# Scores from fp32 rows at four partition offsets instead of stacked bf16 parts, in a fused attention and FFN kernel

## The chip, the cores and the metric

The kernel runs on all 8 cores of one Trainium2 chip. Each core takes one of the 8 sequences of the batch; nothing is exchanged. The metric is the time of the slowest core in microseconds (us). Engines are named as in the profile: PE is TensorE (PEld its loads of the stationary operand), DVE is VectorE, ACT is ScalarE, POOL is GpSimd, SP is SyncE. PSUM has eight banks of 512 fp32 columns.

## The reference, cut to what matters

```python
q = (x @ Wq)                      # x: [8, 256, 256]; 16 heads of 16; per core one x of [256, 256]
c_kv = x @ Wkv_down               # [256, 64]
k, v = c_kv @ Wk_up, c_kv @ Wv_up
q[..., 4:], k[..., 4:] = rope(q[..., 4:]), rope(k[..., 4:])      # 12 of each head's 16 columns
scores = where(causal, -inf, (q @ k.T) * 0.25)                   # per head [256, 256]
x = layernorm(x + softmax(scores) @ v)
g, u = x @ Wg.T, x @ Wu.T         # Wg, Wu: [1024, 256], Wd: [256, 1024]: (int - 128) * scale
x = layernorm(x + (silu(g) * u) @ Wd.T)
```

All in float32.

## The kernel before, in words

The program is written by hand, one queue of instructions per engine, ordered by semaphores; what stands first in a queue is done first. Tokens lie on partitions in two tiles of 128 (`t`). The sixteen heads are worked on in four groups of four (`g`) or eight units of two (`u`).

1. **Projections** (L658 to L676) leave q, k and v in PSUM. DVE multiplies by cosines and sines (`rotate`, L419) and POOL or DVE adds the two products (L261, L462). PE runs ten matmuls of zeros meanwhile (`keep_warm(WARM_ROPE, 3)`, L790).
2. **Splitting.** Scores have to be of fp32 quality, and the kernel feeds PE with bf16. q and k are split into three bf16 parts each (`first_part`, `after_first`, `second_part`, `last_part`), and six slots of 16 columns per head are laid out in `parts`, some of them copies (`repeat` L436, `second_slots` L335, L471 to L476), so that a contraction over 96 rows gives six products of parts. ACT, DVE and POOL share this.
3. **Turning.** `turn(g)` (L678) transposes the 96 columns of each head, 80 transposes in bf16, and ACT (`move_q`, L330) and DVE (`move_k`, L478) copy them into `stack_t`.
4. **Scores for the maxima.** `scores(step)` (L700), twelve steps, writes a causal mask by an identity matmul and adds q times k per head with queries on partitions. Only the needed three of four blocks are computed. `maxima(step)` (L482) takes the row maxima on DVE. `split_maxima` (L492) splits them into three bf16 parts, `turn_maxima` (L743) turns these, and they are copied as twelve more rows below q (`move_maxima` L364, L539 to L543), against rows of minus ones below k that `pick` (L236, L315, L451) supplies.
5. **Scores turned, less the maximum.** `scores_t(u)` (L727), eight units, computes the same scores with keys on partitions over 108 rows, `exponential(u)` (L354) makes the weights `pex`, and POOL zeroes what is not causal (L278) for seven units; the last is masked by PE (L739).
6. **Weighing.** `weigh(g)` (L753) multiplies by v with a column of ones, in fp32, with four heads at four offsets of the output partitions. The result is copied (`move_output`), turned (`turn_output`, L773) and divided; first layer norm (L572 to L579).
7. **Weights of the FFN** come in as integers; POOL converts them (`to_high`, L242) and flags any wide ones (`flag`, L250), PE sums the flags (`sum_weights`, L780), and a branch takes the plain FFN where there are none, as here.
8. **FFN and second layer norm** (L840 to L895, L613 to L645). Before it PE runs nine matmuls of zeros (`WARM_NORM`) and then transposes the normalised x.

Of the kernel before, what the change touches and what calls it, by code (L numbers as in the profile page):

```python
# [7 lines left out]
ALU = mybir.AluOpType  # L8
# [10 lines left out]
P = 128  # L19
# [23 lines left out]
Q_SLOTS, Q_SECOND = (0, 0, 1, 2), 1  # L43
K_SLOTS, K_SECOND = (2, 0, 1, 0), 2
SLOTS = len(Q_SLOTS)
SLOT = [[slots.index(part) for part in range(3)] for slots in (Q_SLOTS, K_SLOTS)]
AGAIN = [SLOTS - 1 - slots[::-1].index(0) for slots in (Q_SLOTS, K_SLOTS)]
ROWS = HD * (SLOTS + 2)


GH = 4
# [3 lines left out]
STEPS = 3 * GROUPS  # L55
S_BANKS = (0, 1, 2, 0, 1, 2, 0, 1, 2, 0, 1, 0)
TCOL = S + P


MAX_ROWS = 3 * GH  # L60

# [7 lines left out]
WARM_START, WARM_ROPE, WARM_NORM, WARM_TURN = 5, 10, 9, 3  # L69


def build(nc, x_tok, x_t, wq, wkv_down, wkv_up, rope_t, gate_w, up_w, down_w, gate_s, up_s, down_s, out):
    with ExitStack() as ctx:
# [3 lines left out]
        def sem(name):  # L77
# [19 lines left out]
        maskb = sb("maskb", [P, GH, P], BF16)  # L97
        maskb_t = sb("maskb_t", [P, TT, P], BF16)
        pick = sb("pick", [P, GH, P])
# [6 lines left out]
        rot = [sb(f"rot{a}", [P, TT, HEADS, HD]) for a in range(2)]  # L106
        swp = [sb(f"swp{a}", [P, TT, HEADS, ROPE]) for a in range(2)]
        rest = [sb(f"rest{a}", [P, TT, HEADS, HD]) for a in range(2)]
        parts = [sb(f"parts{a}", [P, TT, HEADS, SLOTS + 2, HD], BF16) for a in range(2)]
        stack_t = [sb(f"stack_t{a}", [ROWS + MAX_ROWS, HEADS, S], BF16) for a in range(2)]  # L110
        v_aug = sb("v_aug", [P, TT, HEADS, VW])
        mx = sb("mx", [P, TT, HEADS])
        mx_parts = sb("mx_parts", [P, GROUPS, TT, 3, GH], BF16)
        mx_rest = sb("mx_rest", [P, TT, GH])
        pex = [sb(f"pex{u}", [P, UH, 2 * S]) for u in range(UNITS)]
        o_sb = sb("o_sb", [P, 2, S])
# [26 lines left out]
        pair = [ctx.enter_context(nc.psum_tensor(f"pair{n}", [P, UH, 512], F32)) for n in range(2)]  # L143
        bank = [ctx.enter_context(nc.psum_tensor(f"bank{n}", [P, 512], F32)) for n in range(4)]
        ps_qk = [[pair[t][:, a, 0:E] for t in range(TT)] for a in range(2)]
        ps_v = bank[2][:].rearrange("p (t n) -> p t n", t=TT)
        ps_c = bank[3][0:LAT, 0:S]
        ps_tr = [[pair[n][:, a, :].bitcast(BF16)[0:ROWS, :].rearrange("p (h t) -> p h t", h=GH) for a in range(2)]
                 for n in range(2)]
        ps_s = [bank[n][:] for n in S_BANKS]  # L150
        ps_t = [pair[n][:, :, 0:TCOL] for n in range(2)]

        ps_o, ps_x = zip(*((bank[n][:, 0:S], bank[n][:, S:S + TT * P].rearrange("p (t h w) -> p t h w", t=TT, h=GH))
                           for n in (2, 1, 0, 2)))
        ps_m = bank[3][ROWS:ROWS + MAX_ROWS, 0:S]
        ps_wide = bank[3][0:1, 0:FLAG]
        ps_x1 = [bank[n][:, 0:KE * P].rearrange("p (k t) -> p k t", k=KE) for n in (3, 2)]
        ps_g = [pair[n][:, 0, 0:S] for n in range(2)]
        ps_u = [pair[n][:, 1, 0:S] for n in range(2)]
        ps_y = [bank[n][:, 0:E] for n in range(2)]  # L160
# [4 lines left out]
        zeroed, consts, warm_set, ones_set, ones_ready, pick_ready = (  # L165
            sem("zeroed"), sem("consts"), sem("warm_set"), sem("ones_set"), sem("ones_ready"), sem("pick_ready"))
        c_done, q_done, k_done, v_done = sem("c_done"), sem("q_done"), sem("k_done"), sem("v_done")
        c_ready, v_ready = sem("c_ready"), sem("v_ready")
        turned = [sem("q_turned"), sem("k_turned")]
        second_one, second_rest = ([sem(f"{a}_second_{of}") for a in "qk"] for of in ("one", "rest"))  # L170
        repeated = [sem("q_repeated"), sem("k_repeated")]

        rot_ready, part0, rest0, part1, part2 = ([[sem(f"{a}{t}_{name}") for t in range(TT)] for a in "qk"]
                                                 for name in ("rot", "part0", "rest", "part1", "part2"))
        max_rows, tr_done, tr_moved = sem("max_rows"), sem("tr_done"), [sem("q_moved"), sem("k_moved")]
        s_done, reduced, max_part0, max_part1, max_split = (
            sem("s_done"), sem("reduced"), sem("max_part0"), sem("max_part1"), sem("max_split"))
        mt_done, mt_ready, t_done, exp_done = sem("mt_done"), sem("mt_ready"), sem("t_done"), sem("exp_done")
# [40 lines left out]
        def _(pool):  # L219
# [4 lines left out]
            pool.memset(pick[:], 0.0).then_inc(zeroed, 1)  # L224
            pool.memset(maskb_t[:], 0.0).then_inc(zeroed, 1)
            pool.memset(mhalf[:], -0.5)
            pool.wait_ge(zeroed, 5)
            for m in (identb, ident):
# [3 lines left out]
                               pattern=[[0, GH], [-1, P]], channel_multiplier=1).then_inc(consts, 1)  # L232
            for part in range(3):
                if part:
                    pool.wait_ge(pick_ready, part)
                pool.affine_select(out=pick[:], in_=pick[:], compare_op=ALU.not_equal, fill=-1.0,  # L236
                                   base=-ROWS - part * GH, pattern=[[-1, GH], [0, P]], channel_multiplier=1)\
                    .then_inc(pick_ready, 1)
# [19 lines left out]
            for a, t in ((0, 0), (0, 1), (1, 0)):  # L258
                r = rot[a][:, t, :, NOPE:]
                pool.wait_ge(turned[a], 2 * (t + 1))  # L260
                pool.tensor_tensor(r, r, swp[a][:, t], ALU.add).then_inc(rot_ready[a][t], 1)  # L261
# [669 lines left out]
```

## Time and profile before

| | |
|---|---|
| median of 3 runs | 68.81 us (68.67 to 69.12) |
| the profiled execution | 69.76 us |
| its span, slowest core (7) | 68.0 us |
| spans of the other cores | 63.6 to 67.5 us |
| PE busy | 56.0 us (82%) |
| DVE busy | 44.3 us (65%) |
| ACT busy | 32.9 us (48%) |
| POOL busy | 28.1 us (41%) |

The profiled execution took 1.76 us more than the span of its slowest core, which is counted from the first to the last recorded instruction. It is 0.95 us above the median. Busy shares are means over stages of different kinds; a PE that streams at half its clock counts as busy, so the granted clock of a stretch has to be read beside its busy time. One fp32 matmul leaves two records of PE in the trace, one bf16 matmul or one transpose leaves one.

### The profile page before, as it was taken

How to read it: one execution, taken by the hardware profiler on the slowest of the kernel's cores; microseconds unless marked ns; L12 is line 12 of the kernel's file. 1: busy time of each engine (PE TensorE's matmuls, PEld its weight loads, DVE VectorE, ACT ScalarE, POOL GpSimd, SP SyncE). 2: the span in 40 equal slices, each digit the busy share in tenths (PEclk: the TensorE clock that was granted, in tenths of full speed). 3: DMA queues.
4: the chain of work that ended last, by engine and by line, in shares of the span. 5: the costliest groups of instructions: out<-in, count | busy, mean ns of one | idle time of the engine just before them, and what ended most of it. 6: DMA issues, size and time to landing. Idle time of an engine off the chain costs nothing.

```text
span 68.0 us, 1135 instructions; the slowest of 8 cores (63.6 to 68.0 us)
## 1 busy us (share of the span) xinstructions
PE 56.0 (82%) x397; PEld 37.2 (55%) x397; DVE 44.3 (65%) x115; ACT 32.9 (48%) x59; POOL 28.1 (41%) x49
## 2 busy tenths in 40 slices
PE   2947999996869999998999799999929999995000
PEld 1221866543425689965656366434619999993000
DVE  2005345999999339499999795994403888639820
ACT  0702912665080071589879878771323777510000
POOL 6885023489999960000495566904000000000510
PEclk9999999999755555699999999999999999999985
DMA  0668999999400000000000000000000000000021
GB/s 0 178 163 178 256 361 284 331 330 296 145 3 0 0 0 10 0 0 0 0 0 5 0 10 0 0 0 0 10 0 10 5 0 0 0 0 0 0 93 66
DMA packets 3751, 4.65 MB, mean 68 GB/s; under 512 B 992, under 2 KB 3168, under 8 KB 3744
## 3 DMA queue, kind: packets, MB, share of 16 engines
q1 hardware_dynamic: 3200, 4.23, 21.2%
q10 hardware_dynamic: 544, 0.33, 1.7%
q8 instruction: 4, 0.07, 0.4%
q14 instruction: 3, 0.02, 0.1%
HBM read 4.30 MB, written 0.26 MB: 67 GB/s over the span
## 4 chain that ended last, share of the span: by engine, by line
PE 47%; DVE 27%; DMA 8%; issue 6%; POOL 5%; ACT 1%; POOLq 1%; ACTq 1%
PE pair L852 12%; PE pair L694 11%; DMA wq_sb<-wq 8%; DVE mx L490 7%; PE bank L863 6%; PE pair L666 6%; PE bank L652 4%; DVE parts L444 3%; DVE rest L433 3%; POOL w_low L254 3%; DVE mx_rest L500 2%; PE bank L784 2%; DVE parts L440 2%; DVE mx_parts L496 2%; PE pair L672 1%
## 5 line engine op out<-in xcount | busy, mean ns | idle before, releaser
L694 PE MATMUL pair<-identb,parts 128*96 128x128 bf16 (+1 forms) x80 | 11.6, 279 | 1.4 <-DVE parts L444 1.4
L694 PEld LDWEIGHTS pair<-identb,parts 128*96 128x96 bf16 (+1 forms) x80 | 8.1, 147 | 5.2 <-DVE parts L444 1.7
L278 POOL TENSOR_SCALAR_AFFINE_SELECT pex<-pex 128x512 f32<-128x512 f32 x7 | 4.4, 635 | 11.0 <-ACT pex L356 11.0
L652 PE MATMUL bank<-warm 128*128 128x512 bf16 x27 | 7.6, 426 | 1.2 <-DVE warm L412 1.2
L291 POOL TENSOR_TENSOR rstd<-veps,mhalf 128x1 f32<-128x1 f32 x2 | 1.2, 596 | 17.0 <-DVE veps L629 17.0
L332 ACT ACTIVATE stack_t<-pair 96x1024 bf16<-96x1024 bf16 x4 | 4.1, 1020 | 8.1 <-PE pair L694 8.1
L490 DVE TENSOR_REDUCE mx<-bank 128x2 f32<-128x512 f32 (+1 forms) x12 | 7.6, 684 | 0.2 <-PE bank L716 0.2
L852 PE MATMUL pair<-x1t_high,w_high 128*128 128x256 f32 x32 | 6.5, 286 | 1.3 <-issue 1.3
L254 POOL TENSOR_SCALAR w_low<-raw 128x512 fp32r<-128x512 uint32 x12 | 7.3, 628 | 0.0
L247 POOL TENSOR_SCALAR w_high<-raw 128x1024 fp32r<-128x1024 int32 x6 | 7.0, 1185 | 0.0
L606 DVE SCALAR_TENSOR_TENSOR hf<-pair,us_sb,sg 128x256 f32<-128x256 f32 x8 | 3.9, 484 | 4.4 <-PE pair L852 2.7
L356 ACT ACTIVATE pex<-pair 128x768 f32<-128x768 f32 x8 | 6.2, 809 | 1.0 <-PE pair L736 0.9
L852 PE MATMUL pair<-x1t_low,w_high 128*128 128x256 f32 x32 | 6.5, 286 | 0.0
L405 ACT ACTIVATE sg<-pair,gs_sb 128x256 f32<-128x256 f32 x8 | 3.8, 475 | 4.6 <-PE pair L852 4.6
L852 PEld LDWEIGHTS pair<-x1t_high,w_high 128*128 128x128 f32 x32 | 5.0, 191 | 1.8 <-issue 1.4
L652 PEld LDWEIGHTS bank<-warm 128*128 128x128 bf16 x27 | 2.6, 105 | 4.7 <-DVE warm L412 1.2
L852 PEld LDWEIGHTS pair<-x1t_low,w_high 128*128 128x128 f32 x32 | 5.0, 192 | 0.2 <-DVE x1t_low L583 0.2
L451 DVE CAST stack_t<-pick 12x1024 bf16<-12x1024 f32 x2 | 1.5, 776 | 4.5 <-POOL pick L236 4.5
L480 DVE COPY stack_t<-pair 96x1024 bf16<-96x1024 bf16 x3 | 2.1, 686 | 3.3 <-PE pair L694 3.3
L666 PE MATMUL pair<-wq_sb,xt_sb 128*128 128x256 f32 x8 | 3.8, 651 | 0.5 <-DMA wq_sb<-wq 0.5
L784 PE MATMUL bank<-w_low,ones 128*1 128x512 f32 x12 | 4.0, 415 | 0.1
L261 POOL TENSOR_TENSOR rot<-rot,swp 128x192 f32<-128x192 f32 x3 | 1.8, 586 | 5.0 <-DVE rot L427 5.0
(100 smaller groups left out, 118.2 us busy)
## 6 DMA issues: line engine op xcount, KB each, us to landing
raw<-gate_w SPq DMA_DIRECT2D x1, 1024.0 KB, 9.3
raw<-up_w SPq DMA_DIRECT2D x1, 1024.0 KB, 11.9
raw<-down_w SPq DMA_DIRECT2D x1, 1024.0 KB, 14.7
xt_sb<-x_t SPq DMA_DIRECT2D x1, 256.0 KB, 3.3
wq_sb<-wq ACTq DMA_DIRECT2D x1, 256.0 KB, 5.5
res<-x_tok SPq DMA_DIRECT2D x1, 256.0 KB, 14.9
out<-z SPq DMA_DIRECT2D x2, 128.0 KB, 2.0
wkv_sb<-wkv_up SPq DMA_DIRECT2D x1, 128.0 KB, 5.7
```

What stands on the lines that cost most here:

```text
L247: pool.tensor_scalar(high[w][:, cols], raw[:, w, cols], -ZERO_POINT, 1.0, ALU.add, ALU.mult)\
L254: pool.tensor_scalar(wide[n], raw[:, w, part * FLAG:(part + 1) * FLAG].bitcast(U32), THRESHOLD, 1.0, ALU.add, ALU.mult).then_inc(flagged, 1)
L278: pool.affine_select(out=blocks, in_=blocks, compare_op=ALU.is_ge, fill=0.0, base=0, pattern=[[0, UH * TT], [1, P]], channel_multiplier=-1 ...
L332: act.activation(stack_t[0][0:ROWS, g * GH:(g + 1) * GH, :], ps_tr[g % 2][0], ACT.Copy)\
L356: act.activation(pex[u][:, :, 0:TCOL], ps_t[u % 2], ACT.Exp, scale=SCORE_SCALE).then_inc(exp_done, 1)
L490: dve.tensor_reduce(to, by_head, AXIS.X, ALU.max).then_inc(reduced, 1)
L652: pe.matmul(bank[at][:], warm[:, 0:P], warm[:], start=True, stop=True)
L666: op = pe.matmul(ps_qk[0][t], xt_sb[:, k, t * P:(t + 1) * P], wq_sb[:, k, :], start=(k == 0), stop=(k == KE - 1))
L694: op = pe.transpose(ps_tr[g % 2][a][row:row + HD * n, h, t * P:(t + 1) * P], parts[a][:, t, g * GH + h, first:first + n, :].rearrange("p s ...
L784: op = pe.matmul(ps_wide, ones[:], wide[n], start=(n == 0), stop=(n == FLAGS - 1), skip_group_check=True)
L852: op = pe.matmul(ps[f % 2], w[wp][:, k, f * P:(f + 1) * P], x1t[xp][:, k, :], start=(m == 0), stop=(m == len(todo) - 1))
L863: op = pe.matmul(ps_y[t], hid[xp][:, f, t * P:(t + 1) * P], w_down[wp][:, f, :], start=(f == 0 and m == 0), stop=(f == KF - 1 and m == len ...
```

## The change

q and k stay fp32. `stack[a]` holds each head in a lane of 32 columns: 16 of q or k, then for q a column of zeros that receives the negated maximum and for k a column of ones. One fp32 transpose of 128 columns turns four heads at once, and they land at partition offsets 0, 32, 64 and 96. `scores(u)` now works on two heads in two PSUM banks: two masks, two fp32 matmuls of 128 columns, two of 256. The two heads stand at different partition offsets. The negated maxima are written by the reduction itself into the seventeenth column of q, a second turn of q (`turn_less`, two transposes per group) brings them along as a row, and `scores_t(u)` contracts 17 rows. POOL masks five units instead of seven and PE three instead of one; `WARM_NORM` is 6 instead of 9; the flags are summed in one place near the end.

```diff
-Q_SLOTS, Q_SECOND = (0, 0, 1, 2), 1
-K_SLOTS, K_SECOND = (2, 0, 1, 0), 2
...
-S_BANKS = (0, 1, 2, 0, 1, 2, 0, 1, 2, 0, 1, 0)
+LANES = 32
+ROWS = HD + 1
+POOL_MASKED = 5
-WARM_START, WARM_ROPE, WARM_NORM, WARM_TURN = 5, 10, 9, 3
+WARM_START, WARM_ROPE, WARM_NORM, WARM_TURN = 5, 10, 6, 3
...
+        stack = [sb(f"stack{a}", [P, TT, HEADS, LANES]) for a in range(2)]
+        stack_t = [sb(f"stack_t{a}", [P, GROUPS, S]) for a in range(2)]
+        less_t = sb("less_t", [P, GROUPS, S])
+        o_sb = sb("o_sb", [P, GROUPS, S])
...
+        front = [ctx.enter_context(nc.psum_tensor(f"front{n}", [P, UH, 512], F32)) for n in range(2)]
+        back = [ctx.enter_context(nc.psum_tensor(f"back{n}", [P, UH, 512], F32)) for n in range(2)]
...
+            move(0, 0)
+            move(0, 1)
+            move(1, 0)
+            for g in range(GROUPS):
+                move_less(g)
+                for u in range(UH * g, UH * (g + 1)):
+                    exponential(u)
...
+            dve.memset(stack[0][:], 0.0).then_inc(stack_set, 1)
+            dve.memset(stack[1][:], 1.0).then_inc(stack_set, 1)
...
+            for t in range(TT):
+                rotate(1, t)
+                r = stack[1][:, t, :, NOPE:HD]
+                dve.wait_ge(turned[1], 2 * (t + 1))
+                dve.tensor_tensor(r, r, swp[1][:, t], ALU.add).then_inc(rot_ready[1][t], 1)
+            dve.wait_ge(tr_done[1][1], 1)
+            dve.tensor_copy(stack_t[1][:, 2:4, :], ps_turned[1][1]).then_inc(tr_moved[1][1], 1)
+            def maxima(u):
+                dve.wait_ge(s_done, u + 1)
+                of, ps = slice(UH * u, UH * (u + 1)), front[u % 2]
+                dve.tensor_reduce(stack[0][:, 0, of, HD], ps[:, :, 0:P], AXIS.X, ALU.max, negate=True)\
+                   .then_inc(reduced, 1)
+                dve.tensor_reduce(stack[0][:, 1, of, HD], ps[:, :, P:TCOL], AXIS.X, ALU.max, negate=True)\
+                   .then_inc(reduced, 1)
...
+            def turn(a, half):
+                if half == 1:
+                    pe.wait_ge(v_ready, 1)
+                for t in range(TT):
+                    if half == 0:
+                        pe.wait_ge(rot_ready[a][t], 1)
+                    for g in range(2):
+                        first = (2 * half + g) * GH
+                        op = pe.transpose(ps_turned[a][half][:, g, t * P:(t + 1) * P],
+                                          stack[a][:, t, first:first + GH, :].rearrange("p h w -> p (h w)"), ident[:])
+                op.then_inc(tr_done[a][half], 1)
+            def rows_of(h):
+                return slice(h % GH * LANES, h % GH * LANES + HD)
+            def scores(u):
+                g = u // UH
+                if u % 4 == 0:
+                    for a in range(2):
+                        pe.wait_ge(tr_moved[a][u // 4], 1)
+                if u >= 2:
+                    pe.wait_ge(reduced, 2 * (u - 1))
+                heads = range(UH * u, UH * (u + 1))
+                for h in heads:
+                    ps = front[u % 2][:, h % UH, 0:2 * S].rearrange("p (b n) -> p b n", b=2)[:, :, 0:P]
+                    pe.matmul(ps, identb[:], maskb[:], start=True, stop=False, skip_group_check=True)
+                for h in heads:
+                    q, k, ps = stack_t[0][rows_of(h), g, :], stack_t[1][rows_of(h), g, :], front[u % 2][:, h % UH, :]
+                    pe.matmul(ps[:, 0:P], q[:, 0:P], k[:, 0:P], start=False, stop=True, skip_group_check=True)
+                for h in heads:
+                    q, k, ps = stack_t[0][rows_of(h), g, :], stack_t[1][rows_of(h), g, :], front[u % 2][:, h % UH, :]
+                    op = pe.matmul(ps[:, P:TCOL], q[:, P:S], k, start=False, stop=True, skip_group_check=True)
+                op.then_inc(s_done, 1)
+            def turn_less(g):
+                pe.wait_ge(reduced, 4 * (g + 1))
+                if g >= 1:
+                    pe.wait_ge(exp_done, UH * g - 1)
+                for t in range(TT):
+                    op = pe.transpose(ps_less[:, t, :],
+                                      stack[0][:, t, g * GH:(g + 1) * GH, :].rearrange("p h w -> p (h w)"), ident[:])
+                op.then_inc(less_done, 1)
...
+                for h in heads:
+                    q, k, ps = less_t[rows_less(h), g, :], stack_t[1][rows_less(h), g, :], back[u % 2][:, h % UH, :]
+                    pe.matmul(ps[:, 0:S], k[:, 0:P], q, start=True, stop=False, skip_group_check=True)
...
             turn_output(2)
-            sum_weights(6, 7)
+            pe.wait_ge(ones_ready, 1)
+            sum_weights(0, 4)
             turn_output(3)
-            sum_weights(7, FLAGS)
+            sum_weights(4, FLAGS)
```

**How instructions move on PE, around the first scores.** In the rows, `parts` and `pair` are the bf16 parts and their PSUM banks, `stack` the fp32 lanes, `back` and `front` the PSUM banks of after, 128x256 the shape written. Before, from the zeros before the turning to the first scores (32 rows of two shapes in turn are cut to the first two):

```order
L652 MATMUL bank<-warm 128x512 x10
L694 MATMUL pair<-identb,parts 64x128
L694 MATMUL pair<-identb,parts 32x128
...
L694 MATMUL pair<-identb,parts 96x128 x16
L712 MATMUL bank<-maskb,identb 128x512
L716 MATMUL bank<-stack_t 128x128 x4
L719 MATMUL bank<-maskb,identb 128x2x128
L723 MATMUL bank<-stack_t 128x256 x2
L694 MATMUL pair<-identb,parts 96x128 x16
```

The same place of the change:

```order
L505 MATMUL back<-warm 128x512 x10
L540 MATMUL back<-ident,stack 128x128 x16
L563 MATMUL front<-maskb,identb 128x2x128 x2
L566 MATMUL front<-stack_t 128x128 x2
L569 MATMUL front<-stack_t 128x256 x2
```

Sixteen transposes stand where 80 stood, all of them ahead of the first scores, and a unit of scores is two masks and two pairs of matmuls.

**And in the middle of the scores,** where turned maxima, scores and turned scores alternate. Of the change:

```order
L578 MATMUL back<-ident,stack 128x128 x2
L563 MATMUL front<-maskb,identb 128x2x128 x2
L566 MATMUL front<-stack_t 128x128 x2
L569 MATMUL front<-stack_t 128x256 x2
L594 MATMUL back<-less_t,stack_t 128x256 x2
L597 MATMUL back<-less_t,stack_t 128x128 x2
```

There are eight units of L563, L566, L569 and eight of L594, L597, with four pairs of L578 among them.

**On DVE, after the projections.** Before, from the last rotation to the first maxima:

```order
L427 TENSOR_TENSOR rot<-pair,rope_sb 128x256
L433 TENSOR_TENSOR rest<-rot,parts 128x256
L462 TENSOR_TENSOR rot<-rot,swp 128x16x12
L433 TENSOR_TENSOR rest<-rot,parts 128x256
L440 COPY parts<-parts 128x32x16
L433 TENSOR_TENSOR rest<-rot,parts 128x256 x2
L444 TENSOR_TENSOR parts<-rest,parts 128x16x16
L440 COPY parts<-parts 128x32x16
L444 TENSOR_TENSOR parts<-rest,parts 128x16x16 x2
L475 COPY parts<-parts 128x2x4x32 x2
L480 COPY stack_t<-pair 96x1024 x2
L490 TENSOR_REDUCE mx<-bank 128x4
```

The change:

```order
L350 TENSOR_TENSOR stack<-front,rope_sb 128x16x16
L362 TENSOR_TENSOR stack<-stack,swp 128x16x12
L364 COPY stack_t<-back 128x512
L370 TENSOR_REDUCE stack<-front 128x2
L372 TENSOR_REDUCE stack<-front 128x2
```

Twelve instructions of splitting and copying stood between the last sum of the rotation (L462) and the first maxima; now there is one copy.

## Rows read from the trace of the kernel before

**Rows 1.** The page: the span, and the engines.

```profile
span 68.0 us, 1135 instructions; the slowest of 8 cores (63.6 to 68.0 us)
PE 56.0 (82%) x397; PEld 37.2 (55%) x397; DVE 44.3 (65%) x115; ACT 32.9 (48%) x59; POOL 28.1 (41%) x49
```

**Rows 2.** The chain of waits in order of time: start us, us, what.

```profile
19.46 5.65 PE pair L694 x32
25.11 0.43 PE bank L712
...
57.78 0.96 PE pair L852 x8
```

**Rows 3.** Timeline of preparation: start us, us, engine, line, out<-in, count [idle before].

```profile
12.78 2.33 PE L652 MATMUL bank<-warm 128*128 128x512 bf16 x10
...
13.15 0.35 DVE L462 TENSOR_TENSOR rot<-rot,swp 128x192 f32<-128x192 f32 x1
...
13.96 2.06 DVE L433 TENSOR_TENSOR rest<-rot,parts 128x256 f32<-128x256 f32 x2
```

**Rows 4.** Stretches of core 7: from:to, length, busy time by engine, PEclk.

```profile
17.20:19.40 2.20, 1.60 (x8) 0.83 (x8) 2.20 (x3) 0.52 (x1) 2.20 (x3) 0.69 0.30 92
19.40:24.90 5.50, 5.43 (x32) 3.57 (x33) 3.44 (x5) 1.63 (x3) 5.50 (x8) 0.50 0.00 0
24.90:28.20 3.30, 3.30 (x27) 2.87 (x26) 2.02 (x3) 1.64 (x3) 0.08 (x1) 0.50 0.02 5
28.20:41.50 13.30, 12.71 (x138) 8.00 (x135) 11.75 (x31) 11.24 (x18) 5.53 (x9) 1.00 0.01 2
```

**Rows 5.** Timeline of PE where its shapes stand alone, side by side, and change.

```profile
11.82 1.02 PE L675 MATMUL bank<-wkv_sb,c_sb 64*128 64x256 f32 x4
...
24.91 0.63 PE L712 MATMUL bank<-maskb,identb 128*128 128x512 bf16 x1
...
39.01 0.22 PE L736 MATMUL pair<-stack_t 108*128 108x128 bf16 x1
...
39.06 0.27 PE L734 MATMUL pair<-stack_t 108*128 108x256 bf16 x1
...
39.17 0.22 PE L736 MATMUL pair<-stack_t 108*128 108x128 bf16 x1
...
39.32 0.85 PE L768 MATMUL bank<-pex,v_aug 128*17 128x256 f32 x16
...
41.00 0.60 PE L776 MATMUL bank<-ident,o_sb 128*128 128x128 f32 x4
```

**Rows 6.** What touches the turned outputs: duration ns, minimum/median/maximum.

```profile
L776 PE MATMUL bank<-ident,o_sb x8: 270/273/328, 41.0 to 43.8; 128*128 128x128 f32 x8
```

**Rows 7.** Groups by line and shape: count, busy us, mean ns, idle before.

```profile
L675 PE MATMUL bank<-wkv_sb,c_sb 64*128 64x256 f32 x4 | 1.0, 376 | 0.0
...
L490 DVE TENSOR_REDUCE mx<-bank 128x2 f32<-128x512 f32 x8 | 5.2, 682 | 0.0
L356 ACT ACTIVATE pex<-pair 128x768 f32<-128x768 f32 x8 | 6.2, 809 | 1.0 <-PE pair L736 0.9
L328 ACT ACTIVATE v_aug<-bank 128x512 f32<-128x512 f32 x1 | 0.6, 579 | 0.0
L362 ACT ACTIVATE o_sb<-bank 128x256 f32<-128x256 f32 x3 | 1.1, 382 | 0.6 <-PE bank L768 0.6
L278 POOL TENSOR_SCALAR_AFFINE_SELECT pex<-pex 128x512 f32<-128x512 f32 x7 | 4.4, 635 | 11.0 <-ACT pex L356 11.0
L254 POOL TENSOR_SCALAR w_low<-raw 128x512 fp32r<-128x512 uint32 x12 | 7.3, 628 | 0.0
```

**Rows 8.** Timeline from the last exponentials to the FFN.

```profile
40.64 1.51 ACT L356 ACTIVATE pex<-pair 128x768 f32<-128x768 f32 x2
...
44.28 0.20 DVE L510 RECIPROCAL rinv<-bank 128x8 f32<-128x8 f32 x1
...
47.36 0.72 PE L871 MATMUL bank<-ident,x 128*128 128x128 f32 x4
```

More of the change, by code:

```diff
@@ L231, in _ @@
             pool.affine_select(out=maskb[:], in_=maskb[:], compare_op=ALU.is_ge, fill=MASKED, base=0,
[L232 to L238, printed above, removed]
+                               pattern=[[0, 2], [-1, P]], channel_multiplier=1).then_inc(consts, 1)
             pool.affine_select(out=maskb_t[:], in_=maskb_t[:], compare_op=ALU.is_ge, fill=MASKED, base=0,
@@ L255, in flag, with mask @@
                                    THRESHOLD, 1.0, ALU.add, ALU.mult).then_inc(flagged, 1)
[L258 to L261, printed above, removed]
-            pool.wait_ge(part1[0][0], 1)
-            pool.tensor_tensor(parts[0][:, 0, :, SLOT[0][2], :], rest[0][:, 0], parts[0][:, 0, :, SLOT[0][1], :], ALU.subtract)\
-                .then_inc(part2[0][0], 1)
-            to_high(0, 0)
-            to_high(0, 1)
-            for w in (1, 2):
-                for half in range(2):
-                    to_high(w, half)
-            early = FLAGS // 2
-            for n in range(early):
-                flag(n)
-            for u in range(UNITS - 1):
+            for t in range(TT):
+                r = stack[0][:, t, :, NOPE:HD]
+                pool.wait_ge(turned[0], 2 * (t + 1))
+                pool.tensor_tensor(r, r, swp[0][:, t], ALU.add).then_inc(rot_ready[0][t], 1)
+            def mask(u):
                 pool.wait_ge(exp_done, u + 1)
@@ L279, in _ @@
                                    pattern=[[0, UH * TT], [1, P]], channel_multiplier=-1).then_inc(masked, 1)
[L280 to L284 removed]
+            for w in (0, 1):
+                for half in range(2):
+                    to_high(w, half)
+            flag(0)
+            to_high(2, 0)
+            to_high(2, 1)
+            n = 1
+            for u in range(POOL_MASKED):
+                mask(u)
+                for _ in range(2):
+                    flag(n)
+                    n += 1
+            for n in range(n, FLAGS):
                 flag(n)
@@ L651, in keep_warm @@
                 for _ in range(n):
-                    pe.matmul(bank[at][:], warm[:, 0:P], warm[:], start=True, stop=True)
+                    pe.matmul(at, warm[:, 0:P], warm[:], start=True, stop=True)
             pe.wait_ge(warm_set, 1)
-            keep_warm(WARM_START, 3)
+            keep_warm(WARM_START, back[1][:, 1, :])
             pe.wait_ge(ld_xt, 16)
@@ new lines, in scores_t @@
+                heads = range(UH * u, UH * (u + 1))
+                for h in heads:
+                    q, k, ps = less_t[rows_less(h), g, :], stack_t[1][rows_less(h), g, :], back[u % 2][:, h % UH, :]
+                    pe.matmul(ps[:, 0:S], k[:, 0:P], q, start=True, stop=False, skip_group_check=True)
+                for h in heads:
+                    q, k, ps = less_t[rows_less(h), g, :], stack_t[1][rows_less(h), g, :], back[u % 2][:, h % UH, :]
+                    op = pe.matmul(ps[:, S:TCOL], k[:, P:S], q[:, P:S], start=False, stop=u < POOL_MASKED,
+                                   skip_group_check=True)
@@ L753, in weigh @@
+                if u >= POOL_MASKED:
+                    for h in heads:
+                        ps = back[u % 2][:, h % UH, :].rearrange("p (b q) -> p b q", q=P)[:, 0:3:2, :]
+                        op = pe.matmul(ps, identb[:], maskb_t[:], start=False, stop=True, skip_group_check=True)
+                op.then_inc(t_done, 1)
             def weigh(g):
-                pe.wait_ge(masked, min(UH * (g + 1), UNITS - 1))
-                if g == GROUPS - 1:
-                    pe.wait_ge(exp_done, UNITS)
+                pe.wait_ge(masked, min(UH * (g + 1), POOL_MASKED))
```

352 lines of the change are left out of this document (72 added, 280 removed).

## The prediction, made before the changed kernel had run

> **What bounds the kernel now.** I read the page first: PE is busy 82% of a span of 68.0 us, more than any other engine [rows 1]. Then the chain of waits, in order of time. It runs through DVE's splitting of q and k (13.96, L433 [rows 3]), then through 5.65 us of nothing but transposes (19.46, L694), and only at 25.11 through the first mask of the scores [rows 2]. From there it alternates between DVE's maxima and their parts, crosses the turned scores and the exponentials, and stays on PE through the FFN. So the time falls into three stretches: until the first scores; scores to the last exponential, which ends at 40.64 + 1.51 = 42.15 [rows 8]; and a tail of 68.0 - 42.15 = 25.9 us. Third, the clock: PE's granted clock fell from 2.4 to 1.2 GHz within the stretch from 17.2 to 19.4, in which it worked 1.60 of 2.20 us, and stood at 1.00 again from 28.2 [rows 4]. With (1 - 0.69) * 2 * 2.2 = 1.4, 5.5 and 3.3 us that is 10.2 us at half clock, for most of the turning and the first scores.
>
> **Part 1, preparation.** Gone are the eight subtractions, eight rounding copies, the doubling copies and the 80 transposes. Left are the rotation, 16 transposes and four copies. The zeros end their issue at 12.78 + 2.33 less one record's tail, 14.95 [rows 3]. q's sums come before k's last one, which stood at 13.15 with 0.35 us [rows 3]; now DVE has a second sum of k, and POOL, which no longer takes part in k, goes over to converting weights before DVE is through. Beside such conversions DVE's subtractions took 1.03 us each (13.96, 2.06 for two) [rows 3], instead of 0.35. Two such sums put k at 15.0 at the worst; k's transposes come after eight of q, at 14.95 + 0.9 = 15.8, so both are hidden. The memsets of `stack` fall in the first 4 us, when DVE waits for data: nothing, and about 2 us if that cover were gone. An fp32 transpose costs (0.60 - 0.27) / 3 = 0.11 us from start to start [rows 5, 6]. The twelfth starts at 16.2 and has landed by 16.4. ACT copies 512 fp32 columns in 0.58 us [rows 7], three in line from 15.6: the third ends at 17.35. With 0.2 us to hand over, scores begin at **17.5**, where they began at 24.91 [rows 5]: 7.4 us earlier.
>
> **Part 2, from the first score to the last exponential.** An fp32 matmul of 256 columns leaves two records, (1.02 - 0.38) / 3 = 0.215 us apart: 0.43 us, and by half the columns 0.215 for 128 [rows 5, 7]. No row shows two heads at two offsets of the *input* partitions. The nearest is L768: eight fp32 matmuls at four offsets of the *output* partitions, four of 256 and four of 128 columns, which one after the other would take 4 * 0.43 + 4 * 0.215 = 2.58 us, took 0.85 us with the last record's tail [rows 5]. They run side by side. One bound is therefore 0.43 + 0.215 = 0.645 us for a pair of heads in one direction, the other 1.29 us. I take 0.645, since the row at hand is fp32, of the same length, on the same engine. Terms:
>
> - eight `scores`: two masks of 256 bf16 columns at 0.11 (39.06 to 39.17) [rows 5], and 0.645: 8 * 0.865 = 6.9
> - eight `scores_t`: 8 * 0.645 = 5.2
> - changes of the array's division: before L768 the engine took 0.15 us from start to start where 0.05 is usual (39.17 to 39.32, against 39.01 to 39.06) [rows 5], so 0.10 each; and a first load that nothing hides, 328 - 273 = 55 ns [rows 6]. Two changes per unit, one such load, 8 * 0.26 = 2.1; three more masked units add 3 * (0.22 + 0.10) = 1.0
> - four `turn_less`, two transposes each: 0.9; `weigh` 0 and 1: 2 * 0.95 = 1.9
> - waits: `scores(2)` on the first maxima 0.2. `scores_t(2)` and `(4)` each need a copy (0.38) that stands behind an exponential (0.81) on ACT [rows 7]: 0.3 each. `scores_t(6)` 0.7, with `weigh(0)` beside it: 1.5
> - the last exponential with its hand-over: 1.0
>
> Sum 20.5, less 0.4 for what the slower units take out of those waits: **20.1**, so it ends at 37.6 instead of 42.15: 4.5 us gained. DVE needs 0.35 + 0.68 per unit, ACT 0.81 + 0.19, POOL 0.64 + 2 * 0.63 = 1.9 [rows 7]; a unit of PE costs (20.1 - 1.0) / 8 = 2.4. None of the three sets the pace, though POOL is near. The parts of the maxima, twelve-row copies and `pick` are gone with no cost left; they lay beside or on this chain and are in the 17.2 us that it took before.
>
> **Part 3, the tail.** PE turns the normalised x from 47.36, 5.2 us after the last exponential [rows 8]. Four sums of flags now stand between the third and fourth `turn_output`: 4 * 0.22 us. The fourth turn starts 0.5 us later and DVE's last reciprocal, at 44.28 before, 0.2 us later, since DVE came to it late by its own work. The three zeros fewer are covered by DVE's chain, which ends as late as they do. POOL has its flags done before, with 4 us to spare: 0. Cost **+0.2**. The FFN is the same.
>
> **Sum.** -4.5 + 0.2 = -4.3 us. Against the profiled execution's 69.76: 65.5. That one lies 0.95 above the median; from 68.81 it gives **64.5 us**.
>
> **The clock.** The sum has PE at full clock after 15. What preceded the fall [rows 4] were PE's gaps; now keep-warm zeros, 16 transposes without a gap, 0.8 us of rest and then scores follow each other. And full clock came back at 28.2 after 3.3 us that were filled without a gap, more than half of them with transposes, so these do not hold it down. The Trainium skill (TensorE: Matmul & The Clock Gate, Part 4) says that work in transpose mode does not count as PE being busy; by that rule the clock would fall here as before, which is the third rival below. The trace agrees with it in 19.4 to 24.9 and speaks against it at 28.2.
>
> **Rivals.**
>
> *The heads of a pair run one after the other.* For: L768 divides the outputs, not the inputs, and both heads here write the same 128 partitions. Against: different banks, and the order of the code gives each its own rows. Price: 16 * 0.645 = 10.3, less 1.2 us of waits filled: +9.1, 73.6 us. It decides from 0.645 + (4.3 + 1.2) / 16 = 0.99 us per pair and direction. In between lies a figure of the skill's same page (Part 3, measured speedup): four row tiles gave 3.07 times one. An estimate from it is 0.84 us per pair and 2 us more in all.
>
> *The pair runs side by side but its loads do not.* A load of 128 fp32 columns spaced the FFN's passes at 0.96 / 8 = 0.12 us [rows 2]. Eight passes per pair at 0.12 are 0.96 instead of 0.645: +5.0, less 1.2: +3.8, 68.3 us. For: v's loads at L768 are of 17 columns. Against: those of four heads started together.
>
> *The clock falls all the same.* Half clock for as long as before, 10.2 us, costs 5.1: 69.6 us; half as long 67.1. For: short contractions fill few rows, and the trace shows none. Against: above.
>
> *The turned scores are not the bound and the time stays*, if instruction fetch or POOL's flags took the place: nothing in the rows has more than 2 us there; part of the last chance.
>
> **Numbers.** Forecast 0.52, own range 63.0 to 66.0 (no waits and no exposed loads; the 0.84 us pair). Loads 0.14, clock 0.12, one after the other 0.13, something else 0.09. Leaving out the serial case, the full clock fall and half of the rest is 0.20, so the range is **63.0 to 68.8**. A measurement here tells 1%, 0.7 us. Faster (below 68.1): 0.52, part of the loads' case 0.08, of the clock's 0.07, of the rest 0.05 = 0.72. Slower (over 69.5): 0.13 and 0.03 = 0.16. Within 1%: 0.12.
>
> **What would show it.** First mask at 17.5. Two heads' records starting within 20 ns of each other, 0.65 us per pair and direction. PEclk 1.00 from 15 on. Last exponential ending near 37.6, ACT's copy of the turned maxima waiting behind an exponential. The prediction is wrong if PE's records of a pair follow each other, if a pair takes more than 1 us, or if PEclk is 0.50 after 18.

## The result, and the profile after

| | before | after |
|---|---|---|
| median of 10 runs each | 69.19 us (68.67 to 69.90) | 74.09 us (73.39 to 75.01) |
| the profiled execution | 69.76 us | 74.21 us |
| its span, slowest core | 68.0 us (core 7) | 72.1 us (core 3) |

The ratio is 1.069, with a 95% interval of 1.064 to 1.074: the changed kernel is slower by 7%. The forecast was 64.5 us with a range up to 68.8, and a chance of 0.16 on slower. It was wrong by 9.6 us and in its sign. The medians take in slow runs too (one half of the chip takes over 1% longer at a lower clock, or the run is over 1.5% above the fastest), and of the kernel with 32 rows and four fills all five runs are of that kind, of the one with 24 rows five of six.

The page of the changed kernel, where `back` and `front` are the PSUM banks of the turned scores and of the scores:

```profile
span 72.1 us, 1066 instructions; the slowest of 8 cores (70.6 to 72.1 us)
PE 61.9 (86%) x402; PEld 40.4 (56%) x402; DVE 32.1 (45%) x90; ACT 21.7 (30%) x42; POOL 21.8 (30%) x41
PEclk9999999999975555555555555569999999999955
L285 ACT ACTIVATE pex<-back 128x768 f32<-128x768 f32 x8 | 6.5, 811 | 13.8 <-PE back L597 8.0
L594 PE MATMUL back<-less_t,stack_t 17*128 17x256 f32 x32 | 9.6, 699 | 0.5 <-ACT less_t L294 0.5
L569 PE MATMUL front<-stack_t 16*128 16x256 f32 x32 | 7.1, 534 | 0.0
```

DVE, ACT and POOL each lost what the diff takes from them: 44.3 became 32.1, 32.9 became 21.7, 28.1 became 21.8 us [rows 1]. PE has about as many records as before, and yet it is busy 5.9 us longer. The PEclk line says why. Before, PE was slow for a stretch of the turning; now it is slow for 14 slices of 40 in a row and for parts of the two beside them, from the fourth unit of scores on.

The same in stretches of core 3. The columns are those of [rows 4]: from and to, length, busy time of PE, PEld, DVE, ACT and POOL with their counts, then PEclk.

```profile
13.60:16.90 3.30, 2.92 (x22) 2.13 (x20) 0.94 (x3) 1.57 (x3) 2.77 (x4) 1.00 1.04 313
16.90:20.80 3.90, 3.83 (x33) 2.21 (x34) 2.58 (x6) 0.00 (x0) 2.35 (x3) 1.00 0.19 58
20.80:43.20 22.40, 21.93 (x163) 14.24 (x161) 6.81 (x14) 7.23 (x12) 9.60 (x16) 0.50 0.01 1
43.20:48.10 4.90, 4.90 (x40) 2.14 (x39) 2.47 (x10) 2.50 (x4) 0.00 (x0) 0.50 0.00 2
48.20:55.80 7.60, 6.30 (x32) 3.15 (x31) 3.14 (x16) 2.13 (x7) 0.71 (x1) 1.00 0.01 2
```

The clock falls at 20.8, after 3.9 us in which PE was busy 3.83, and stays at 1.2 GHz for 22.4 + 4.9 = 27.3 us, during which PE is busy 98% of the time. Before it was 10.2 us [rows 4]. All eight cores show it (mean clocks 0.787 to 0.807, spans 70.6 to 72.1 us). Gaps like those of before do not precede this fall: PE was busy 6.75 of the 7.2 us ahead of it, where in [rows 4] it was busy 1.60 of 2.20.

PE's timeline shows the first units at full clock, and a later piece where scores (L566, L569) and turned scores (L594) meet. Columns: start us, us, engine, line, out<-in, shapes, count.

```profile
16.96 0.38 PE L563 MATMUL front<-maskb,identb 128*128 128x256 bf16 x2 [0.45 <-ACT stack_t L276]
17.27 0.49 PE L566 MATMUL front<-stack_t 16*128 16x128 f32 x4
17.60 0.60 PE L569 MATMUL front<-stack_t 16*128 16x256 f32 x4
18.13 0.39 PE L563 MATMUL front<-maskb,identb 128*128 128x256 bf16 x2
...
21.24 0.58 PE L566 MATMUL front<-stack_t 16*128 16x128 f32 x2
21.41 0.79 PE L594 MATMUL back<-less_t,stack_t 17*128 17x256 f32 x2
```

The first mask starts at 16.96 (forecast 17.5). A pair of heads takes 0.33 us for the 128-column matmuls (17.27 to 17.60) and 0.53 us for the 256-column ones with the change back to masks (17.60 to 18.13), so the two heads do run side by side: one after the other they would need 0.43 and 0.86 us by the record spacing of before. A unit takes 1.17 us from mask to mask. At 21.41 the turned scores of one pair start while scores of another are under way. The four heads then take 1.75 us until the next masks (21.24 to 22.99), where two at a time would need 4 * 0.645 = 2.58 at half clock.

The last exponential, and the chain of waits behind it (start us, us, what):

```profile
42.96 0.81 ACT L285 ACTIVATE pex<-back 128x768 f32<-128x768 f32 x1 [2.72 <-PE back L602]
```

```profile
43.78 2.69 PE front L617 x32
...
50.64 1.31 PE front L505 x6
51.95 0.60 issue
52.55 0.65 PE front L710 x4
```

It ends at 43.77. The forecast said 37.6, and before it was 42.15 [rows 8]. The 7.95 us won by the early start (24.91 to 16.96) are more than lost at half clock. The weighing and the sums of flags run at half clock too: the 32 records of L617 take 2.69 us.

### The profile page after: what moved, and what is told of

It is laid out like the page before. It is cut to its first block, busy times and chain, and to the rows that moved or that the text cites. A ratio compares the mean times of both kernels' runs of the same rounds, so it can differ in the third digit from the quotient of the medians.

```text
span 72.1 us, 1066 instructions; the slowest of 8 cores (70.6 to 72.1 us)
## 1 busy us (share of the span) xinstructions
PE 61.9 (86%) x402; PEld 40.4 (56%) x402; DVE 32.1 (45%) x90; ACT 21.7 (30%) x42; POOL 21.8 (30%) x41
## 4 chain that ended last, share of the span: by engine, by line
PE 81%; DMA 5%; issue 3%; ACT 3%; DVE 2%; POOLq 1%; POOL 1%
PE back L691 11%; PE front L617 8%; PE back L594 7%; PE front L569 6%; DMA wd_sb<-wkv_down 5%; PE front L566 5%; PE front L702 5%; PE front L519 5%; PE front L563 5%; PE back L633 5%; PE back L597 3%; PE back L505 3%; PE back L578 3%; PE front L505 3%; PE back L514 3%
## 5 line engine op out<-in xcount | busy, mean ns | idle before, releaser
L285 ACT ACTIVATE pex<-back 128x768 f32<-128x768 f32 x8 | 6.5, 811 | 13.8 <-PE back L597 8.0
L594 PE MATMUL back<-less_t,stack_t 17*128 17x256 f32 x32 | 9.6, 699 | 0.5 <-ACT less_t L294 0.5
L691 PE MATMUL back<-x1t_low,w_high 128*128 128x256 f32 x32 | 6.7, 286 | 0.7 <-issue 0.7
L569 PE MATMUL front<-stack_t 16*128 16x256 f32 x32 | 7.1, 534 | 0.0
L691 PE MATMUL back<-x1t_high,w_high 128*128 128x256 f32 x32 | 6.5, 286 | 0.0
L597 PEld LDWEIGHTS back<-less_t,stack_t 17*128 17x128 f32 x32 | 5.4, 331 | 0.9
L617 PE MATMUL front<-pex,v_aug 128*17 128x256 f32 (+1 forms) x64 | 5.7, 522 | 0.0
L566 PE MATMUL front<-stack_t 16*128 16x128 f32 x32 | 5.5, 431 | 0.0
L372 DVE TENSOR_REDUCE stack<-front 128x2 f32<-128x512 f32 x8 | 5.5, 682 | 0.0
L597 PE MATMUL back<-less_t,stack_t 17*128 17x128 f32 x32 | 5.1, 416 | 0.0
L594 PEld LDWEIGHTS back<-less_t,stack_t 17*128 17x128 f32 x32 | 4.2, 309 | 1.3 <-ACT less_t L294 0.9
```

Of the source, the lines that this page charges most:

```text
L285: act.activation(pex[u][:, :, 0:TCOL], back[u % 2][:, :, 0:TCOL], ACT.Exp, scale=SCORE_SCALE).then_inc(exp_done, 1)
L372: dve.tensor_reduce(stack[0][:, 1, of, HD], ps[:, :, P:TCOL], AXIS.X, ALU.max, negate=True)\
L566: pe.matmul(ps[:, 0:P], q[:, 0:P], k[:, 0:P], start=False, stop=True, skip_group_check=True)
L569: op = pe.matmul(ps[:, P:TCOL], q[:, P:S], k, start=False, stop=True, skip_group_check=True)
L594: pe.matmul(ps[:, 0:S], k[:, 0:P], q, start=True, stop=False, skip_group_check=True)
L597: op = pe.matmul(ps[:, S:TCOL], k[:, P:S], q[:, P:S], start=False, stop=u < POOL_MASKED, skip_group_check=True)
```

## The experiments

Theory A: a matmul's weight for the clock depends on how many rows of the array the matmuls that run together fill, and two heads of 16 rows each fill too few. Rival B: something else about them (fp32 at input offsets, the changes of the array's division, the short pieces) brings the clock down. The expectations of the first four runs hold a third theory, called C there: PE rests too much between units. It is not the theory C on the branch further down.

**Both scores with 32 rows.** The lane of a head is 32 wide. Its rest holds zeros in q and ones in k, so a contraction over the whole lane gives the same scores.

```diff
-                return slice(h % GH * LANES, h % GH * LANES + HD)
+                return slice(h % GH * LANES, (h % GH + 1) * LANES)
...
-                return slice(h % GH * LANES, h % GH * LANES + ROWS)
+                return slice(h % GH * LANES, (h % GH + 1) * LANES)
```

> The contractions of scores and scores_t take all 32 rows of a lane instead of 16 and 17; the added rows of q are zeros, so the scores are the same, and the shapes that stream are the same. Theory A (what holds TensorE's clock up is how many rows of the array work, so 16 of 128 rows per head count for little): the clock falls later or not at all, mean granted clock above 0.85 instead of 0.80, and the time comes down to 65 to 70 us. Theory B (fp32 matmuls that run side by side do not count, whatever their rows): clock 0.80 and 74.1 us, unchanged. Theory C (the clock falls because PE rests too much between units): unchanged too, since the rests are the same.

Measured: 63.14 us (62.53 to 63.35), ratio to before 0.907 (0.898 to 0.916). Its page:

```profile
span 61.0 us, 1066 instructions; the slowest of 8 cores (58.1 to 61.0 us)
PE 50.8 (83%) x402; PEld 34.5 (57%) x402; DVE 32.1 (53%) x90; ACT 21.6 (35%) x42; POOL 21.7 (36%) x41
PEclk9999999999999999999999999999999999999955
L594 PE MATMUL back<-less_t,stack_t 32*128 32x256 f32 x32 | 5.0, 425 | 0.5 <-ACT less_t L294 0.5
L569 PE MATMUL front<-stack_t 32*128 32x256 f32 x32 | 4.8, 376 | 0.0
```

And the stretches of its slowest core, 4, that answer to those at half clock in after:

```profile
20.80:34.60 13.80, 13.33 (x166) 9.21 (x168) 6.80 (x15) 7.27 (x12) 9.42 (x16) 1.00 0.01 2
34.60:40.70 6.10, 6.08 (x54) 2.66 (x54) 4.55 (x24) 3.42 (x7) 0.71 (x1) 1.00 0.00 1
```

The same 402 matmuls in the same order, with more rows of zeros and ones under them, and the clock stays at 1.00. The 163 records that took 22.4 us in after are here 166 in 13.8 us. 10.95 us between 74.09 and 63.14 is what the clock cost. This version beats both kernels. Everything that B names is still there (fp32, the input offsets, the changes of division, the short pieces), and so are the rests between units, so neither B nor the theory of the rests can be what brought the clock down. The time lies below the 65 to 70 us that I had expected.

**Fills of zeros in the scores.** Behind the masks, eight matmuls that add zeros to the banks of the scores, over 128 rows of the array; and the same in sixteen pieces over the 16 rows of the unit's own heads. Rows and sizes of all other matmuls are those of after.

```diff
+                for n in range(8):
+                    pe.matmul(front[u % 2][:, n % UH, TCOL:512], warm[0:128, 0:P], warm[0:128, 0:P], start=False,
+                              stop=True, skip_group_check=True)
```

> Eight matmuls of zeros over 128 rows, 128 columns each, go between the masks and the heads of each scores unit, into columns of PSUM that nobody reads. They cost 8 * 8 * 0.053 = 3.4 us at full clock. Theory A: the clock stays up through the scores, mean above 0.95, and the time is 64.5 + 3.4 = 68 us. Theory B: also better than 74.1, since these are ordinary matmuls, but only as far as they fill the time: the clock may stay up too. Theory C: the added work replaces no rest, clock near 0.80 and 74.1 + 2 * 3.4 = 81 us.

```diff
+                for n in range(16):
+                    h = heads[n % UH]
+                    pe.matmul(front[u % 2][:, n % UH, TCOL:512], warm[rows_of(h), 0:P], warm[rows_of(h), 0:P],
+                              start=False, stop=True, skip_group_check=True)
```

> Sixteen matmuls of zeros over 16 rows, 128 columns each, eight at either head's offset, at the same place as the eight over 128 rows in the run before. Side by side they take the same 3.4 us at full clock. Theory A: they hold nothing up, clock near 0.80, time 74.1 + 6.8 = 81 us at half clock. Theory B (fp32 alone does not count, bf16 does): like the run before, 68 us. Theory C: 81 us.

Measured: 65.26 us (65.00 to 65.42) with fills of 128 rows, 79.99 us (79.28 to 80.50) with fills of 16 rows. One stretch through the scores of each, first of the kernel with 128-row fills (core 5), then of the one with 16-row fills (core 1):

```profile
17.00:38.00 21.00, 20.12 (x263) 15.27 (x266) 10.05 (x21) 7.71 (x13) 11.54 (x18) 1.00 0.02 5
```

```profile
17.00:46.00 29.00, 28.53 (x290) 19.43 (x286) 8.61 (x17) 7.00 (x11) 12.60 (x20) 0.53 0.04 14
```

Both keep PE busy for over 95% of the stretch, and both still hold the 16-row fp32 matmuls with their changes of division. With wide work mixed in the clock is 1.00, with narrow work mixed in it is at its lower level for nearly all of it. Adding work does not help, adding wide work does, although it costs 8 matmuls per unit. Both fills are zeros in bf16, so neither the data nor the type makes the difference; a weaker B, by which bf16 work counts and fp32 does not, had 68 us for the fills of 16 rows and is out by 12.

**32 rows in one of the two scores only.** Of the first experiment's two edits, one each.

> Only scores contracts 32 rows; scores_t keeps 17. Theory A1 (the rows that an instruction names are what counts, and they add up over what runs side by side): the first scores run alone until about 21, so the clock no longer falls there; it may fall later, where scores_t with 17 rows has its share. Between 63.1 and 74.1 us, nearer to 63: about 65. Theory A2 (every instruction's rows must be many, whatever runs beside it): as the changed kernel, 74 us.

> Only scores_t contracts 32 rows; scores keeps 16. Theory A1: the clock falls after the first scores (18 to 21) as in the changed kernel, since no scores_t has run by then, and stays down, since to bring it up again takes more than to hold it: about 73 us. Theory A2: 74 us. If the clock comes back during the scores, 67 to 70 us.

Measured: 63.27 us (63.20 to 63.31) with 32 rows in `scores` alone, 73.89 us (73.73 to 74.72) with 32 rows in `scores_t` alone. Of the second kernel's page:

```profile
PEclk9999999999965555555555555579999999999999
L594 PE MATMUL back<-less_t,stack_t 32*128 32x256 f32 x32 | 9.6, 699 | 0.5 <-ACT less_t L294 0.5
L569 PE MATMUL front<-stack_t 16*128 16x256 f32 x32 | 7.1, 534 | 0.0
```

The 16-row scores alone bring the clock down. On the slowest core it falls between 20.0 and 20.5 (0.83 in that stretch, 0.50 behind it), and the first turned scores start at 21.40; once down it stays down though half of what follows has 32 rows. With 32-row scores the 17-row turned scores are harmless: they run mixed with scores, transposes and weighing. This is the outcome of A1 in the expectations, by which the rows of what runs side by side add up (about 65 and 73 us); A2, by which every instruction needs many rows, had 74 us for the first kernel and falls.

**24 rows in both.** The edit is the first one with `+ 24`.

> Both contract 24 rows. If rows are counted one by one, this lies between 16 and 32 and the clock may fall in some of the cores or late: 64 to 73 us. If what counts is whether a full strip of 32 rows is used, 74 us; if the step is between 16/17 and more, 63 us.

Measured: 74.07 us (73.48 to 74.63), the time of the slowest core. The cores of the profiled execution (us from the first to the last instruction, mean granted clock):

```profile
core 0: 71.5 us, clock 0.784
core 1: 71.2 us, clock 0.799
core 2: 61.8 us, clock 0.980
...
core 7: 59.3 us, clock 0.995
```

Two cores fall and take 71 us, six hold and take 59 to 62. Over the six executions two to four cores fell, and not always the same ones. So 24 rows are on the edge, and the metric, which takes the slowest core, shows only the bad side. With 16 rows nearly every core falls, but not quite every one: in one of twelve executions of after one core held (clock 0.978, 61.8 us). With 32 rows in both scores none of the 32 cores of four executions fell (0.970 at the least). 24 rows are no cure for this metric, which hides that 30 of the 48 cores held.

**32 rows and four fills per unit.** Meant to see whether the 32-row kernel is short of anything that fills could still give.

```diff
+                for n in range(4):
+                    pe.matmul(front[u % 2][:, n % UH, TCOL:512], warm[0:128, 0:P], warm[0:128, 0:P], start=False,
+                              stop=True, skip_group_check=True)
```

> Both: 32 rows per head, and four matmuls of zeros over 128 rows per scores unit (4 * 8 * 0.053 = 1.7 us at full clock). Theory A: clock above 0.95, 64.5 + 1.7 = 66 us, the fastest of these four. Theory B: no better than eight fills on 16 rows. Theory C: above 74.1 us.

Measured: 68.69 us (67.64 to 72.40), 5.6 us more than without fills. That is far more than 32 short matmuls cost (I had expected 66 us in all), and it is not in the scores. The chain of waits of its slowest core, at the end of the zeros ahead of the FFN:

```profile
40.55 1.31 PE front L505 x6
41.86 3.85 issue
45.70 1.11 PE front L713 x4
```

For 3.85 us PE waits for nothing that the profile shows. After it the clock is down (four transposes in 1.11 us, against 0.65 in after). The next runs are about this gap.

**The kernel before, with zeros between its batches of transposes.** It too lost time to the clock [rows 4]; here PE's gaps in the turning are filled.

```diff
+                        if g == 0 and (a, t) != (1, 1):
+                            keep_warm(4, 3)
```

> The kernel before, with four matmuls of zeros (128 rows, 512 columns) after each of the first three batches of transposes, where PE waited for DVE. If PE's rests between 15 and 19.5 were what lowered its clock there, the clock stays at 1.00, the turning and the first scores run up to 4 us shorter (half of 10.2, less what DVE holds up), and the time falls from 69.3 to 65 to 67 us. If the transposes of 32 and 64 columns were what lowered it, the clock falls all the same and the time is 69.3 us or more.

Measured: 71.11 us (70.83 to 71.40), ratio 1.029 (1.020 to 1.039): slower, where I had expected 65 to 67. The early fall is gone (the clock is 1.00 from 17 to 44.7), and the last exponentials start at 37.95 instead of 40.64 [rows 8]. But the gap is there again, in the chain of waits:

```profile
42.83 1.89 PE bank L652 x8
44.72 3.41 issue
48.13 1.12 PE bank L873 x4
```

Both kernels with the gap have a longer program on PE than the one they come from. A branch stands in PE's queue at just that place. Theory C: the gap depends on where in PE's program the branch lies, so that code has to be fetched. Rival D: it depends on what runs.

**Moving the branch without changing the work.** The early zeros, which stand where PE would wait, are cut into more and shorter pieces. Three kernels: the one before with zeros added (20 of 128 columns and 47 of 109, 52 matmuls more, 64 more than before), the one with 32 rows and four fills (20 of 128 and 27 of 190, 32 more), and the one with 32 rows, without fills (the same 32 more). The edit of the last two:

```diff
-            keep_warm(WARM_START, back[1][:, 1, :])
+            keep_warm(20, back[1][:, 1, :], 128)
...
-            keep_warm(WARM_ROPE, back[0][:, 0, :])
+            keep_warm(27, back[0][:, 0, :], 190)
```

> The kernel before with the added zeros between its batches of transposes (the run before this one of that kind, 71.11 us), and with the early zeros cut into smaller pieces: 20 of 128 columns instead of 5 of 512, 47 of 109 instead of 10 of 512. The work in columns is the same, PE's program is 52 matmuls longer. Theory C: the 3.41 us in which PE waited for nothing recorded ahead of the FFN come from the place of the branch in PE's program, so that its code had not been fetched; moved by 64 matmuls against the kernel before, as in the run with fills of 128 rows, the gap shrinks to at most 1 us. Expected 71.1 - 2.8 = about 68.3 us, and the issue gap before the nine zeros' successors at 0 to 1 us. Rival D: the gap comes from what the engine does (its clock, its queue of waits) and not from the program's place: 71.1 us, the gap again 3.4.

> 32 rows and four fills of 128 rows per unit (68.69 us, with an issue gap of 3.85 us ahead of the FFN), with the early zeros cut into pieces (20 of 128 columns, 27 of 190), so 32 matmuls longer. Theory C: this puts the branch where it was in the run with eight fills per unit (64 matmuls more than the changed kernel), whose gap was 0.69: 65 to 65.5 us, gap below 1 us. Rival D: about 68.7 us, gap 3.8.

> The kernel with 32 rows in both scores (63.14 us, gap 0.6 to 0.68), with nothing changed but the early zeros cut into pieces (20 of 128 columns, 27 of 190): 32 matmuls longer, as the one with four fills was. Theory C: the gap of 3.4 to 3.9 us appears here too, with no fill anywhere in the scores: 66 to 67 us, and the clock falls after it. Rival D: 63.1 to 63.5 us, gap 0.6.

| kernel | without the split | with the split | gap ahead of the FFN |
|---|---|---|---|
| before, zeros in the turning | 71.11 | 66.22 (65.86 to 66.61) | 3.41, then none |
| 32 rows, four fills | 68.69 | 63.05 (62.86 to 63.67) | 3.85, then 0.68 |
| 32 rows | 63.14 | 66.83 (66.41 to 69.23) | 0.63, then 3.77 |

The split takes the gap from two kernels and gives it to the third. PE's timeline around the branch in the last, and then in the one with four fills:

```profile
39.30 0.59 PE L505 MATMUL front<-warm 128*128 128x512 bf16 x2
43.66 1.11 PE L710 MATMUL front<-ident,x 128*128 128x128 f32 x4 [3.77 <-issue]
```

```profile
40.81 1.24 PE L505 MATMUL front<-warm 128*128 128x512 bf16 x5
42.73 0.66 PE L713 MATMUL front<-ident,x 128*128 128x128 f32 x4 [0.68 <-issue]
```

The first half of C holds and D falls: the gap goes by the place of the branch, and not by the work. In the third kernel nothing was changed in or after the scores, and it lost 3.7 us: 3.1 in the gap, the rest at the lower clock after it. Of the first kernel I had expected 68.3 us, since I had counted the gap alone; without it the clock holds behind it too (from 48.2 to 55: 0.76 with the gap, 1.00 without).

For the second half, that code is fetched in the gap, there is a sign. The profile lists transfers of instructions as a queue of their own (q8), 0.02 MB each, and after the weights have landed little else moves. What the DMA engines moved, in GB/s, in 40 slices of 1.125 us from 15 us on; first in the kernel with 32 rows and the split, then in the one with four fills and the split:

```profile
GB/s 294 217 180 115 0 0 0 0 0 0 0 15 0 0 0 0 0 0 7 0 0 0 0 15 0 0 15 0 0 0 0 0 0 0 0 0 0 0 0 0
```

```profile
GB/s 296 263 101 0 0 0 0 0 0 0 0 0 0 15 0 0 0 0 0 0 22 0 0 0 0 15 0 0 0 0 0 0 15 0 0 0 0 0 0 117
```

In the first, the transfer in the slice from 40.9 to 42.0 lies in the gap (39.89 to 43.66). In the second the last one before the branch lies in the slice from 37.5 to 38.6, ahead of its gap (42.05 to 42.73). It is so on every core: in the three kernels with the long gap each of the 24 cores has one such transfer in the gap, and PE goes on 2.4 to 2.9 us after it; no core of the other kernels has one in its short gap. That the transfer is what PE waits for is argued from this, not shown.

What C doesn't settle is which places are good. Of the lengths tried, counted against the kernel without edits, 0, 64 and 128 more matmuls (the last with 16-row fills, 0.63 us) have no long gap, 12 and 32 more have one. I expected 65 to 65.5 us of the four fills and got 63.05. The fills put the last exponential 1.4 us later (35.56 against 34.19), but this kernel has also no second wait a little after the branch, where the one with 32 rows alone has 0.82 us.

## Why the prediction was wrong

**The start** was right: 17.5 forecast, 16.96 measured. The twelve instructions of splitting and 64 of the transposes had lain on the path and had no cover to leave behind. DVE's first sum of k, beside POOL's conversions, took 1.16 us instead of 0.35, near the 1.03 assumed; the second took 0.47, so k was ready at 14.23 and not at 15.0. Both were hidden, as said.

**Two heads side by side** was right, which excludes the first two rivals. At full clock a unit of scores took 1.17 us, against 0.865 and two changes of 0.10 plus 0.055 of load, 1.12. The chain from the first score to the last exponential can be checked on the kernel with 32 rows, which is the forecast's case (full clock): from 16.76 to 34.19 + 0.81 = 35.00, 18.2 us, where the sum said 20.1. The sum was pessimistic by 1.9 us. It set scores and turned scores one behind the other, and they overlap: at 21.41 in after four heads at four offsets are under way. With 32 rows a unit of scores and one of turned scores took 1.20 us together (22.06 to 23.26), where the sum has 0.865 + 0.645 + 0.26 = 1.77.

**The tail** was right in that same kernel, 61.0 - 35.0 = 26.0 us, where 25.9 + 0.2 was forecast. In after it is 72.1 - 43.77 = 28.3: 2.3 more, for the weighing and the sums of flags still at half clock.

So with the clock up, the steps give 64.5 where 63.14 was measured. They were further off than that: in spans they give 37.6 + 26.1 = 63.7 against 61.0. What brings 64.5 nearer is the 0.95 us taken off for a profiled execution above the median, and the profiled one of the 32-row kernel (62.99) was not above it: that much was luck.

**The step that failed is the clock**, "The sum has PE at full clock after 15", and it cost 10.95 us. The reasoning asked what precedes a fall, found PE's gaps in [rows 4], saw that the new kernel leaves none, and concluded that it holds. In before the gaps were the visible cause: filled with zeros, the fall is gone. That does not single them out, though, since the zeros are 128 rows wide, and wide fills also held the clock up over narrow work without gaps (65.26 us). In after the clock fell without such gaps.

The sentence "short contractions fill few rows, and the trace shows none" stood in the third rival as the argument for it, and there it should have set the price too. A row that does not exist bounds nothing, so the clock of 16-row matmuls was unknown, and the interval belonged around it from full clock to half clock for as long as such matmuls run. I priced the rival at the 10.2 us of before, although its mechanism, once true, holds through all the scores. By the forecast's own terms, PE's work of part 2 doubled is 6.9 + 5.2 + 3.1 + 0.9 + 1.9 = 18.0 us more at the most: an outer end at 82.5 us, where the range ended at 68.8. What came was less, 10.95, since the first three units still ran at full clock, and a group of two units grew from 3.38 (L578 at 23.26 and 26.64, 32 rows) to 5.04 us (25.14 and 30.18, after) and not to twice as much. In the slow kernel the turned maxima are back before PE has got to them, so both units of a group run scores and turned scores four wide (26.46 and 28.60); in the fast one the first unit's turned scores still follow its scores (24.59 behind 24.17) and only the second's start beside them (25.79). The rival had the right mechanism at 69.6 us with a chance of 0.12; the right price makes it the case that decides the sign. Two of the numbers do not close either: 69.6 lies above the 69.5 from which slower was counted, but the chance of that case is not in the 0.16, and the pair of 0.84 us adds 2 us to 64.5, so 66.5 and not the 66.0 of the forecast's own range.

The passage on transposes was a side issue. The Trainium skill (TensorE: Matmul & The Clock Gate, Part 4) says that work in transpose mode does not count as PE being busy in the same way. The trace of before agrees in one place: through 5.5 us of transposes alone, with PE busy 5.43, the clock stayed at 0.50 [rows 4]. No run here shows a fall from them: in after and in the kernel with 32 rows sixteen of them end at 16.5 or before at clock 1.00, and the kernel before with its gaps filled runs 24 with short zeros behind each batch of eight and then 24 more without any ahead of the first scores, at 1.00. In which measure each of these kinds counts was not separated.

**What the change is worth.** Against the kernel as it was, 63.14 to 69.3 us with 32 rows. But before lost time to the clock too, and with its gaps filled and its branch at a place without the gap it takes 66.22, 3.1 us less. Against that the change brings 3.1 us (63.14, or 63.05), not six.

## What to carry to other kernels

When a change makes contractions short, ask what the clock will do before counting the time saved, and price the answer for the whole stretch in which they run. If an array's division leaves rows of a lane idle, contract over the whole lane with zeros: it cost nothing here and was worth 11 us. After any change in the number of instructions ahead of a branch, look in the chain for "issue" at the branch before judging the change: a gap of 3.4 to 3.9 us came and went here with the number of early matmuls, their work unchanged, and that is as much as most edits are worth.

## What the runs showed of the hardware that I had not expected

- Scores from fp32 matmuls of 16 and 17 rows per head, two or four heads side by side, ran 22.4 us at the granted clock 0.50 with PE busy 98%. With 32 rows per head the same instructions ran at 1.00. With 24 rows, two to four of eight cores fell in each of six executions.
- Of mixed work the width decides as well: with fills over 128 rows 1.00 (65.26 us), with twice as many fills over 16 rows 0.53 (79.99 us).
- Four fp32 matmuls at four input offsets ran at the same time though they belong to two different steps of the program and write different banks (21.41 in after).
- PE stood still for 3.41 to 3.85 us at a branch in three kernels (slowest cores; 3.19 to 4.07 over all cores), with one transfer of instructions in the gap, and for at most 0.69 in the others, with none; cutting early matmuls into pieces moved the gap in or out. Why 0.6 us is left in most of them stayed open.
